# A conditioned feed-forward block on one core: set-up order, row sums, x's squares and ternary pieces placed in other slots

## The diff under test

In the set-up, x's four tiles are normalised in two pairs, tile 2 partly on ScalarE; two tiles are turned early; gate weights are made before val weights; the exponents are made in place (3 steps instead of 5); the products of slot 0 are written out by operand (`first_products`) with the turns of weights 1 and 2 between them; and the idle matmuls are placed anew. `load_up(3)` stands ahead of `load_rows(1)`, and `load_rows(2)` and `load_x(1)` move into the slots. Squares and scalings of chunk 1's x, and the row sums, go one to a slot. The ternary pairs move from slots 7 to 14 to slots 9, 11, 12, 13, 14, 15, 17 and 19 (16 is the first of chunk 1).

```diff
         def w_bank(jj):
-            return (GATE[1], VAL[1]) if jj == 1 else (Y, TB)
+            return (VAL[1], GATE[1]) if jj == 1 else (Y, TB)
         def x_bank(k):
-            return (GATE[0], TA, VAL[0], HY)[k]
+            return (GATE[1], TA, VAL[0], HY)[k]
         def piece_q(p):
-            return s_bc[:, :].bitcast(BF16)[:, (p % 2) * 512:(p % 2 + 1) * 512]
+            return xr[:, 0, :].bitcast(BF16)[:, (p % 2) * 512:(p % 2 + 1) * 512]
 # slots of chunk 0 for chunk 1's x: squares, scalings, lower halves, DMA turns
-            (0, 0, 1, 1)   (5, 5, 6, 6)   (6, 6, 7, 7)   (7, 7, 8, 8)
+            (1, 2, 3, 4)   (5, 6, 7, 8)   (6, 7, 8, 9)   (7, 8, 9, 10)
         def row_in(c, j):
-            return c + 1 < NCH and ((is_first(c) and j == 4) or (c % 2 == 1 and j == 2))
+            return c + 1 < NCH and ((is_first(c) and j == 4) or (c % 2 == 1 and j == 6))
         def mean_slot(c):
-            return 1 if is_first(c) else 5
+            return 4 if is_first(c) else 5
+        def pairs_in(c, j, late=0):
+            return [i for i, slot in enumerate((9, 11, 12, 13, 14, 15, 17, 19)) if slot + late == FT * c + j]
 # SyncE, slots
-                    if not last and not first and j == 1:
+                    if first and j == 1:
+                        load_rows(2)
+                    if not last and j == (0 if first else 1):
                         load_x(c + 1)
 ...
-                        load_pieces(0)
-                    if first and 7 <= j < 14:
-                        load_pieces(j - 6)
+                    for i in pairs_in(c, j, -1):
+                        load_pieces(i)
 # SyncE, set-up
+            load_up(3)
             load_rows(1)
-            load_rows(2)
-            load_up(3)
             sp.dma_start(bu_bc[:, :], ...)
-            load_x(1)
 # ScalarE, slots
-                    if first and 7 <= j < 15:
-                        for p in (2 * (j - 7), 2 * (j - 7) + 1):
+                    for i in pairs_in(c, j):
+                        for p in (2 * i, 2 * i + 1):
 ...
-                    if first and j >= 8:
-                        copy_pieces(j - 8)
-                    if first and j < 6:
-                        for m in {4: (4, 5), 5: (6, 7)}.get(j, (j,)):
+                    for i in pairs_in(c, j, 1):
+                        copy_pieces(i)
+                    if first and j < 8:
+                        for m in ((0, 1, 2, 3, 4, 6, 7, 5)[j],):
 # ScalarE, set-up
-            for t in range(TT - 2):
+            for t in (0, 1, 3):
                 square_x(0, 0, t)
             w_square(0)
+            act.wait_ge(x_rstd, 2)
+            act.activation(xn[:, 2, :], xn[:, 2, :], ACT.Copy, scale=rstd[:, 2:3]).then_inc(x2_scaled, 1)
             w_square(1)
-            w_hi_half(0)
-            for k in range(KD):
+            x_hi_first(0)
+            w_hi_half(0, (0,))
+            for k in range(1, KD):
                 x_hi_first(k)
+            w_hi_half(0, (1,))
+            for i in (1, 0):
+                act.wait_ge(w_expd, 6)
+                act.activation(upn(1, i), upn(1, i), ACT.Copy, scale=winv[:, 2 + i:3 + i]).then_inc(w1_scaled, 1)
             w_square(2)
             w_hi_half(1)
 # VectorE, slots: the mean moves from slots 6 and 7 to slot 8, behind h
-                    if first and 7 <= j < 15:
-                        quant_pieces(j - 7)
+                    for i in pairs_in(c, j):
+                        quant_pieces(i)
 # VectorE, set-up
+            dve.tensor_scalar(sc_now[:, :], sc[:, :, 0], inv2[:, 0:1], 2.0 ** X_BITS, ALU.mult, ALU.mult).then_inc(sc_copied, 1)
+            w_exponents(1)
+            w_scale(0, (1,))
+            x_lo_first(0)
+            w_lo_half(0, (0,))
+            for k in range(1, KD):
+                x_lo_first(k)
+            w_lo_half(0, (1,))
+            scale_descales(0, 4)
 ...
-            w_lo_half(0)
-            for k in range(KD):
-                x_lo_first(k)
-            w_exponents(1)
-            w_scale(1)
             w_exponents(2)
 # TensorE, slot 0
+            def first_products():
+                pe.wait_ge(w_hi_done, 1)
+                pe.wait_ge(x_hi_done, 1)
+                high_high(0, gate, GATE[0])
+                turn_w(0, (1,))
+                pe.wait_ge(ta_freed, 1)
+                high_low(0, gate, GATE[0])
+                pe.wait_ge(x_hi_done, 2)
+                high_high(1, gate, GATE[0])
+                pe.wait_ge(w_lo_done, 1)
+                low_high(0, gate, GATE[0])
+                low_high(1, gate, GATE[0])
 ...
+                for k in (2, 3):
+                    pe.wait_ge(ta_freed, k + 1)
+                    mm = high_low(k, gate, GATE[0])
+                mm.then_inc(gate_full, 1)
+                pe.wait_ge(w_hi_done, 2)
+                for k in range(KD):
+                    high_high(k, val, VAL[0])
+                turn_w(1)
+                pe.wait_ge(w_lo_done, 2)
 ...
+                turn_w(2)
 # TensorE, set-up: idle matmuls 5, 6, 6, 6, 10 become 8, 4, 9, 4, 4, 4, 16
-            for t in range(TT):
-                pe.wait_ge(x_scaled, t + 1)
-                for k in range(KD):
+            for t in range(2):
+                pe.wait_ge(x_scaled, t + 1)
+                for k in range(KD):
+                    pe.transpose(x_bank(k)[:, t * P:(t + 1) * P], xn[:, t, k * P:(k + 1) * P], identf[:, :])
 ...
-            turn_w(0)
+            turn_w(0, (0,))
+            pe.wait_ge(setup_dve, 4)
+            keep_busy(16, VAL[1])
```

More of the change, by code:

```diff
@@ L20 @@
 X_BITS = 9
+EXPONENT = 0x7F800000
+ONE_EXPONENT = 2.0 ** 23
 W_BITS = 14
@@ L221, in squares_in @@
         def squares_in(c, j):
-            return [t for t, a in enumerate((0, 0, 1, 1) if is_first(c) else (2, 3, 4, 5)) if a == j]
+            return [t for t, a in enumerate((1, 2, 3, 4) if is_first(c) else (2, 3, 4, 5)) if a == j]
         def scalings_in(c, j):
-            return [t for t, a in enumerate((5, 5, 6, 6) if is_first(c) else (8, 9, 10, 11)) if a == j]
+            return [t for t, a in enumerate((5, 6, 7, 8) if is_first(c) else (8, 9, 10, 11)) if a == j]
         def lower_in(c, j):
-            return [t for t, a in enumerate((6, 6, 7, 7) if is_first(c) else (9, 10, 11, 12)) if a == j]
+            return [t for t, a in enumerate((6, 7, 8, 9) if is_first(c) else (9, 10, 11, 12)) if a == j]
         def turns_in(c, j):
-            return [t for t, a in enumerate((7, 7, 8, 8) if is_first(c) else (10, 11, 12, 13)) if a == j]
+            return [t for t, a in enumerate((7, 8, 9, 10) if is_first(c) else (10, 11, 12, 13)) if a == j]
         def row_in(c, j):
-            return c + 1 < NCH and ((is_first(c) and j == 4) or (c % 2 == 1 and j == 2))
+            return c + 1 < NCH and ((is_first(c) and j == 4) or (c % 2 == 1 and j == 6))
         def ta_row(b):
@@ L462, in norm_x @@
             def norm_x(n):
-                pool.wait_ge(ms_done, n + 1)
+                pool.wait_ge(ms_done, n + 2)
                 pool.tensor_tensor(rstd[:, :], ss[:, :], mhalf[:, :], ALU.pow).then_inc(x_rstd, 1)
@@ L468, in run @@
                     norm_x(c + 1)
-            norm_x(0)
+            for i in range(2):
+                two = slice(2 * i, 2 * i + 2)
+                pool.wait_ge(ms_done, i + 1)
+                pool.tensor_tensor(rstd[:, two], ss[:, two], mhalf[:, two], ALU.pow).then_inc(x_rstd, 1)
             chunks(run)
@@ L506, in x_high @@
             def x_high(n, t):
-                act.wait_ge(x_scaled, TT * n + t + 1)
+                act.wait_ge(x_scaled, TT * n + t)
                 if t == 0 and n > 1:
@@ L514, in copy_row @@
                 if b > 0:
-                    act.wait_ge(x_scaled, TT * 2 * b)
+                    act.wait_ge(x_scaled, TT * 2 * b - 1)
                 act.activation(sc_row[:, :], TA[:, :], ACT.Copy).then_inc(ta_freed, 1)
@@ L524, in w_square, with w_hi_half @@
                     act.activation(xr[:, 1, :], upn(jj, i), ACT.Square, accum_out=wss[:, m:m + 1]).then_inc(w_squared, 1)
-            def w_hi_half(jj):
-                for i in range(2):
-                    m, ft = 2 * jj + i, jj + FT * i
+            def w_hi_half(jj, halves=range(2)):
+                for p in halves:
+                    i = 1 - p
+                    m, ft = 2 * jj + p, jj + FT * i
                     act.wait_ge(w_turned, m + 1)
@@ L561, in run @@
                     if first:
-                        act.wait_ge(desc_done, max(1, j - 1))
+                        act.wait_ge(desc_done, max(1, j))
                     if not (first and j < 2):
@@ L670, in w_exponents @@
                 dve.wait_ge(w_squared, 2 * jj + 2)
[L671 to L674, removed]
+                dve.tensor_scalar(wexp[:, a:b], wss[:, a:b].bitcast(I32), 24, 23,
+                                  ALU.logical_shift_right, ALU.logical_shift_left).then_inc(w_expd, 1)
@@ L675, in w_exponents @@
+                dve.wait_ge(w_expd, 3 * jj + 1)
```

(181 more changed lines are left out.)

16 lines of the change are left out of this document (5 added, 11 removed).

## The computation

```python
scale = cond @ norm_w.T + 1.0                        # per batch, 512 values
h = x * (scale[:, None, :] * lax.rsqrt(ms + EPS))    # x: (4, 1024, 512), ms = mean of x*x
u = h @ up_w.T                                       # up_w: (4096, 512)
val, gate = jnp.split(u, 2, axis=-1)
h = val * gelu(gate)
hq = act_quant(h)            # 127 / max|h| of a row, rounded
wq = weight_quant(down_w)    # ternary: round(w / mean|down_w|), clipped to -1..1
x = hq @ wq.T + x
# second layer: per-batch weights Wd + dWd, Wu + dWu, with dW = (cond @ Wdd.T + bdd) * 0.1
down = relu(x @ Wd_b.T + bd)
out = x + down @ Wu_b.T + bu
```

## Where the time went without the edit

| what | value |
|---|---|
| time, median of 3 runs | 964.22 us (964.22 to 965.14) |
| profiled execution: its time / its span | 964.68 us / 962.8 us |
| TensorE busy | 945.7 us (98%), 5296 matmuls |
| VectorE / ScalarE / GpSimd busy | 690.6 / 435.6 / 52.7 us |
| TensorE busy in 0 to 18.6 us | 12.33 us, granted clock 0.99 |
| 18.6 to 27.1 us | 8.48 us, granted clock 0.82 |
| 44 to 60 us | 16.00 us, granted clock 1.00 |
| 60 to 80 us | 17.70 us, granted clock 0.91 |
| 115 to 130 us | 14.02 us, granted clock 1.00 |
| 165 to 800 us | 635 us of 635 |
| bytes moved | 141.95 MB |

### One profiled run, no edit

The page is one execution under the profiler, slowest core; times in us unless marked ns, Lnnn a source line. Parts: engine busy times, 40 slices in busy tenths (PEclk is TensorE's granted clock), DMA queues, the critical chain, the costliest instruction groups (busy, mean ns, idle before and its releaser), DMA issues.

```text
span 962.8 us, 13718 instructions
## 1 busy us (share of the span) xinstructions
PE 945.7 (98%) x5296; PEld 467.1 (49%) x5296; DVE 690.6 (72%) x1095; ACT 435.6 (45%) x801; POOL 52.7 (5%) x52
## 2 busy tenths in 40 slices
PE   7999999999999999999999999999999999999997
PEld 5555544444444444444444444444444444445585
DVE  5869887875877677866877587866977675256665
ACT  4878757322751257322752156312742256214343
POOL 1000000000000000000000000000000000000564
PEclk9999999999999999999999999999999999999999
DMA  9446543464435642564536743574436641320584
GB/s 331 150 137 165 174 160 99 142 183 124 153 122 154 175 132 98 151 177 122 164 110 164 168 146 92 154 182 118 148 112 182 167 138 55 94 77 23 183 298 175
DMA packets 103770, 141.95 MB, mean 147 GB/s; under 512 B 35732, under 2 KB 41368, under 8 KB 103192
## 3 DMA queue, kind: packets, MB, share of 16 engines
q1 hardware_dynamic: 103704, 141.06, 48.6%
HBM read 112.72 MB, written 20.97 MB: 139 GB/s over the span
## 4 chain that ended last, share of the span: by engine, by line
PE 95%; DVE 2%; ACT 1%; issue 1%; DMA 1%; SPq 0%; DVEq 0%; ACTq 0%
PE bank L1003 23%; PE bank L1004 22%; PE bank L1005 22%; PE bank L1056 10%; PE bank L1015 6%; PE bank L1066 1%; PE bank L980 1%; PE bank L1181 1%; PE bank L1173 1%; PE bank L1212 1%; PE bank L1202 1%; PE bank L1204 1%; PE bank L1213 1%; PE bank L1203 1%; PE bank L1194 1%
## 5 line engine op out<-in xcount | busy, mean ns | idle before, releaser
L1003 PE MATMUL bank<-x_split,w_hi 128*128 128x512 f16 x1024 | 389.4, 380 | 2.3 <-DVE x_split L706 2.3
L1004 PE MATMUL bank<-x_split,w_hi 128*128 128x512 f16 x1024 | 389.0, 380 | 0.0
L1005 PE MATMUL bank<-x_split,w_lo 128*128 128x512 f16 x1024 | 388.8, 380 | 0.0
L754 DVE STREAM_TRANSPOSE delta_reg<-delta_reg 128x512 f32<-128x512 f32 x256 | 261.2, 1111 | 13.1 <-PE bank L1015 13.1
L576 ACT ACTIVATE g<-h 128x512 f32<-128x512 f32 x128 | 80.7, 630 | 272.5 <-DVE h L851 272.5
L851 DVE SCALAR_TENSOR_TENSOR h<-bank,desc,g 128x512 f32<-128x512 f32 x128 | 94.7, 740 | 106.1 <-issue 78.2
L1003 PEld LDWEIGHTS bank<-x_split,w_hi 128*128 128x128 f16 x1024 | 100.5, 98 | 128.0 <-issue 10.6
L565 ACT ACTIVATE g<-bank,desc 128x512 f32<-128x512 f32 x128 | 87.6, 685 | 164.1 <-PE bank L1005 163.9
L1005 PEld LDWEIGHTS bank<-x_split,w_lo 128*128 128x128 f16 x1024 | 100.4, 98 | 121.4 <-issue 1.1
L1004 PEld LDWEIGHTS bank<-x_split,w_hi 128*128 128x128 f16 x1024 | 100.3, 98 | 112.6 <-issue 0.8
L1056 PE MATMUL bank<-wqT,qreg 128*128 128x512 fp8e4 x448 | 101.3, 379 | 0.0
(11 more groups left out here) (164 smaller groups left out, 622.3 us busy)
## 6 DMA issues: line engine op xcount, KB each, us to landing
delta_reg<-in_L_cond_Wdd SPq DMA_DIRECT2D x64, 512.0 KB, 3.7
delta_reg<-in_L_cond_Wdu SPq DMA_DIRECT2D x64, 512.0 KB, 3.7
qreg<-in_L_cond_up_w SPq DMA_DIRECT2D x32, 256.0 KB, 4.4
xr<-in_x SPq DMA_DIRECT2D x30, 256.0 KB, 4.0
x_scratch<-xr SPq DMA_DIRECT2D x30, 256.0 KB, 4.5
xn<-in_x SPq DMA_DIRECT2D x7, 1024.0 KB, 6.3
h<-in_L_cond_down_w SPq DMA_DIRECT2D x4, 1024.0 KB, 7.8
qreg<-in_L_cond_down_w SPq DMA_DIRECT2D x16, 256.0 KB, 3.7
```

The lines of the kernel that those rows point to most:

```text
L754: last = dve.transpose(natT[:, t, kk, :, :].rearrange("p a (r e) -> p e a r", e=4), nat[:, u % NAT, kk, :])
L1003: pe.matmul(bank[:, :], w_hi[:, k, cols], xh[:, par, k, :], start=(k == 0), stop=False)
L1004: pe.matmul(bank[:, :], w_hi[:, k, cols], xl[:, par, k, :], start=False, stop=False)
L1005: mm = pe.matmul(bank[:, :], w_lo[:, k, cols], xh[:, par, k, :], start=False, stop=(k == KD - 1))
```

## Timing with the edit

The edit hardly moved the run time (-0.33%).

| what | before | after |
|---|---|---|
| time, median of 6 runs | 964.83 us | 961.66 us |
| ratio, 95% interval | | 0.9967 (0.9957 to 0.9977) |
| profiled execution: time / span | 964.68 / 962.8 us | 961.10 / 959.3 us |
| TensorE busy | 945.7 us | 944.5 us |
| first up product starts | 18.62 us | 14.79 us |

The kernel got 3.2 us faster, about half of the 6.7 us that were forecast; the time lies 0.66 us above the upper end of the range.

What follows compares the result with a forecast made beforehand. TensorE was taken to bound the span wherever it has operands, so only its gaps in the set-up and first chunk count: -3.5 - 3.9 + 0.7 = -6.7, so 957.5 us, range 953.5 to 961.0.

Steps and rivals of the forecast that it cites:

- set-up: Set-up and first slot: first product at about 16.2 us, most of eight slow steps gone, slot 1 beginning 3.5 us earlier; -3.5 us.
- spreading ScalarE's work over slots: Slots 5 to 7: one half and one tile to a slot leave ScalarE about 5.8 us of work in 6.5; -3.9 us.
- slots 9 to 15 and the border: Chunk border: slot 15's ternary pair between last absmax and scale chain adds about 1.2 us on VectorE; +0.7 us.
- half pace: First products, until 21.8 us: 0.43 us each instead of 0.22; most of eight slow steps, 1.7 us, would go.
- Pairs in chunk 1 fit VectorE's slack: Chunk 1: the ternary pairs there cost nothing, as TensorE may run a slot ahead.
- The strongest way to the other side: Pairs in slots 15 to 19 starve TensorE twice, clock falling, 2 x 4 us; set-up gives nothing: 968.3 us; slower 0.04.

## Review

### Why the prediction was wrong

The kernel went from 964.83 to 961.66 us, ratio 0.9967 (0.9957 to 0.9977), 3.2 us where 6.7 us were forecast. The gain comes from the set-up; what was forecast for spreading ScalarE's work over slots is mostly missing, because a loop of waits between VectorE and ScalarE sets the pace there (6.80 us against TensorE's 6.05 us a slot), and ternary pairs moved behind the chunk border made TensorE wait. With the new set-up, loads and squares, and with x's scalings, the row sums, the mean and the ternary pairs in their old slots, the kernel took 960.77 us, against 961.15 us for the whole change on the same chip. The spreading over slots saves time in chunk 0 and gives it back in chunk 1: from TensorE's turns of weights in slot 5 to its third group of weight deltas, in chunk 1, the trace of before has 125.65 us and that of after 126.09 us. Which part of the set-up (order of the work, exponents, loads, x's squares) gives how much isn't shown; no run took them apart.

Where TensorE's turns of weights and its deltas stand in the two traces gives the account, in us, with the three ternary turns (0.45 us each) that only move into chunk 1 taken out:

| step of the forecast | forecast | measured |
|---|---|---|
| set-up, at the turns of slot 5 (55.34 us before, 51.29 after) | -3.5 | -4.05 |
| slots 5 to 8, at the turns of slot 9 (84.17 and 78.46, less one ternary turn) | -3.9 | -1.2 |
| slots 9 to 15 and the border, at the turn of the absmax (128.91 and 122.63, less three ternary turns in all) | +0.7 | +0.3 |
| chunk 1, at the third group of deltas (180.99 and 177.38) | 0 | +1.3 |
| sum | -6.7 | -3.6 |

**The set-up came out near its size, in part by luck.** The forecast put the first product at 16.2 us instead of 18.6, waits of 1 to 1.5 us inside the first slot, most of 1.7 us of half pace gone, and slot 1 3.5 us earlier. These terms give at most 3.1 us (2.4 + 1.7 - 1.0), not 3.5. The trace has 14.79 us, no listed wait in the first slot and slot 1 4.91 us earlier, of which 0.86 us go before slot 5, in part in a wait of 0.64 us for scaled weights. So a start and a first slot that were both better than forecast met a loss that wasn't in it. The half pace of the first products is gone as forecast: they start 0.43 us apart before and 0.22 us after. These are the two levels of the clock, 1.2 and 2.4 GHz (granted clock 0.54 in 18.6 to 22 us before, 1.00 in 14 to 22 us after). The Trainium skill, in "TensorE: Matmul & The Clock Gate", section "Wait — 56ns, not 53.3ns?", gives 426.7 and 215.7 ns for 512 columns at them, and the trace agrees. Taking out the 16 idle matmuls directly before slot 0 left the time at 961.06 us and the granted clock at 1.00 in 14 to 22 us.

**The step that failed is "with one half and one tile to a slot ScalarE has about 5.8 us of work in 6.5: -3.9".** It was said of one row sum and one x tile to a slot, and took all 3.9 us that slots 5 to 8 lost before as won; 1.2 us were. ScalarE's work was even less, 5.17 us busy in a round of 6.80 us, and wasn't what bound. The slots are bound by a loop through two engines that each go by their own order: the low half of the weights, h, the exponents, the scaling of weights and the scaling of x on VectorE, then x's high half, the row sum, gelu and the weights' high half on ScalarE, and back. Once around takes 6.80 us, while a slot of TensorE takes 6.05 us; so the loop uses up 0.75 us of TensorE's lead in each slot, until TensorE waits, 0.53 us for weights and 1.52 us for the mean, which VectorE makes behind the loop's low half. ScalarE meanwhile sat idle 1.43 us a slot, with the row sum of 1.13 us behind the step that waited. With nothing but the row sum put ahead of x's high half, the same work took 959.10 us, 2.05 us less, and the way from slot 5 to slot 9 fell from 27.17 to 24.64 us. This is the larger part of what was missing: 1.2 and 2.5 us are nearly the 3.9 us, so the loss was sized right, but what sets it is the loop, of which ScalarE's work is only a part. The trace of the kernel before shows this already: in the slots that were taken for full, ScalarE sat idle for VectorE's scaled x for 1.70 us up to 62.01 us and for 1.77 us up to 70.84 us.

**"Pairs in chunk 1 fit VectorE's slack" was wrong.** This put the ternary pairs behind the border at nothing; chunk 1 cost 1.3 us. In slot 19 VectorE waits for ScalarE's rounding of the pair (2.29 us, to 148.68 us) ahead of work that TensorE needs, and TensorE waits 0.55 and 0.53 us. Here too a share of busy time had stood for a dependency. With the pairs in slots 9 to 16 the kernel took 959.47 us, 1.68 us less, and both waits were gone. The border, forecast at +0.7 us because the pair of slot 15 stands between the last absmax and the scale chain, cost 0.3 us, and not there: from TensorE's turn of the absmax to its turn of the scales it is 3.08 us in both traces (128.91 to 131.99 and 122.63 to 125.71), so the pair's delay of the chain is hidden. What was lost lies ahead of that turn, where the wait is 1.23 instead of 0.98 us.

**The two account for the miss.** With both edits, the row sum ahead of x's high half and the ternary pairs in slots 9 to 16, the kernel took 957.37 us, ratio to the kernel before 0.9925, where the whole change had 961.15 us and 0.9966 on another chip: 3.8 us less. The forecast was 957.5 us, or 6.7 us gained; this kernel gained 7.1 us on the kernel before on its own chip (964.44 us), so that the two times meet so closely is partly chance. From the turns of slot 5 to the third group of deltas it gains 3.46 us on the kernel before, where the forecast had 3.9 - 0.7 = 3.2 us. The strongest way to the other side that was named, two waits of TensorE around the pairs of slots 15 to 19 with a fallen clock behind each, came half true: two waits, of half a microsecond each, and a granted clock that stayed at 1.00 (148 to 160 us).

The page "Perfetto Trace Analysis" of the Trainium skill, section "Optimization Strategy", says to look for the gaps on the engine that limits and then make what releases them start sooner. This case agrees: the earlier row sum, which left every engine's work as it was, let what TensorE waits for start sooner and took 2.05 us off.

### What to carry to other kernels

Spreading work over slots is priced by the longest way around between engines, not by the busy sum of one: follow the chain of waits in the stretch until the same step comes again, and compare that period (6.80 us here) with the slot of the engine that limits (6.05 us). On an engine that goes by its own order, put a step that depends on nothing ahead of one that waits for another engine; it then costs nothing while it fills the wait. Work that is moved behind a border meets the load there, so look at who waits for whom in the new slots, and take out of the account what was only postponed.

### What the runs showed of the hardware

A wait of TensorE didn't always bring its clock down, and not always at once. Behind the wait of 2.30 us in the kernel before, the granted clock was 0.79 on average in 70 to 77 us, and the eight turns right behind the wait took 1.97 us instead of 1.04. With the scalings, row sums and pairs in their old slots and the new set-up, behind a wait of 2.14 us, it was 0.81 in 63 to 72 us; but there the eight turns took 1.11 us, and it was the products behind them, from 66.94 to 69.88 us, that stood 0.43 us apart. After the change, with waits of 0.53 and 1.52 us in 65 to 79 us, it stayed at 1.00. Busy times of stretches show it, the first of the kernel before, the second of the kernel with the old slots, the others of the kernel after (window, its length, busy time and count of TensorE's matmuls, of its weight loads, of VectorE, ScalarE and GpSimd, then the granted clock, the DMA share and GB/s):

```profile
70.00:77.00 7.00, 7.00 (x32) 4.04 (x32) 6.51 (x20) 5.18 (x11) 0.00 (x0) 0.79 0.29 60
...
63.00:72.00 9.00, 6.86 (x30) 3.30 (x29) 8.40 (x21) 6.30 (x15) 0.00 (x0) 0.81 0.15 30
...
58.00:65.00 7.00, 6.94 (x37) 3.51 (x36) 4.74 (x13) 5.37 (x12) 0.00 (x0) 1.00 0.35 96
65.00:72.00 7.00, 6.47 (x34) 3.27 (x33) 5.34 (x14) 5.38 (x13) 0.00 (x0) 1.00 0.41 112
72.00:79.00 7.00, 5.47 (x30) 2.85 (x29) 5.30 (x17) 5.00 (x11) 0.00 (x0) 1.00 0.68 187
```

They also show that a stretch can be bound while TensorE, VectorE and ScalarE are all busy for less than the whole of it: in 65 to 72 us they are at 6.47, 5.34 and 5.38 of 7 us.
